# An edge sort that keeps half of its keys in PSUM between stages

**Profiler page.** How to read it: one execution, slowest core, us unless ns; L and a number is a source line. 1 busy time by engine, 2 the same in 40 slices (tenths; PEclk the granted TensorE clock), 3 DMA queues, 4 the chain that set the end, 5 groups by cost and what they waited for, 6 DMA issues and landing times.

```text
span 9375.4 us, 182807 instructions
## 1 busy us (share of the span) xinstructions
PE 6694.5 (71%) x41106; PEld 5248.2 (56%) x41106; DVE 5348.5 (57%) x9645; ACT 5841.1 (62%) x16681; POOL 6821.2 (73%) x7038
## 2 busy tenths in 40 slices
PE   6778787786677777777667777777767555555555
PEld 5666666665566666666556666666644333333333
DVE  4777777775587666677546555555555333333334
ACT  3666666664466666555535666666656777777776
POOL 4777777776777777777777777777764777777775
PEclk8999999998899999999989999999998777777777
DMA  6555566654455555565545665566556222222222
GB/s 146 162 163 160 161 164 159 157 164 119 125 156 150 154 151 153 151 149 148 145 125 151 168 158 165 165 160 156 163 171 220 54 54 54 54 54 54 54 54 67
DMA packets 897431, 1252.02 MB, mean 134 GB/s; under 512 B 187690, under 2 KB 604714, under 8 KB 896380
## 3 DMA queue, kind: packets, MB, share of 16 engines
q1 hardware_dynamic: 656660, 785.18, 27.2%
q0 software_dynamic: 224992, 461.63, 22.1%
q10 hardware_dynamic: 15408, 0.88, 0.1%
HBM read 824.72 MB, written 424.03 MB: 133 GB/s over the span
## 4 chain that ended last, share of the span: by engine, by line
POOL 41%; issue 24%; DMA 13%; PE 9%; ACT 4%; ACTq 3%; POOLq 3%; DVE 2%; SPq 0%; DVEq 0%
POOL agg L907 33%; DMA agg<-tab_b,idx_all 8%; PE ps L1274 7%; POOL work L964 6%; DMA work<-z_tab,work 4%; ACT agg L1391 3%; POOLq L900 2%; POOL work L879 2%; ACTq L1376 2%; DVE tab_a L2234 1%; PE ps L1250 1%; ACTq L1391 1%; PE ps L1251 1%; ACT agg L1323 0%; ACT tab_a L1491 0%
## 5 line engine op out<-in xcount | busy, mean ns | idle before, releaser
L907 POOL DMA_INDIRECT agg<-tab_b,idx_all x4992 | 4885.3, 979 | 1640.5 <-issue 1221.2
L1025 PE MATMUL ps<-tab_a 128*128 128x128 f32 x20544 | 3076.0, 284 | 1.7 <-issue 1.7
L1025 PEld LDWEIGHTS ps<-tab_a 128*128 128x128 f32 x20544 | 2867.2, 202 | 1.9 <-issue 1.8
L1391 ACT ACTIVATE agg<-agg 128x128 f32 x5136 | 1165.8, 297 | 2409.3 <-POOLq L893 2322.0
L1023 PE MATMUL ps<-ident,agg 128*128 128x128 f32 x5136 | 1475.4, 287 | 1494.4 <-ACT agg L1391 1419.2
L1754 DVE TENSOR_TENSOR_SCAN agg<-agg,ps 128x512 f32<-128x512 bf16 x1284 | 1639.1, 1277 | 1092.6 <-PE ps L1032 1088.0
L964 POOL DMA_INDIRECT work<-z_tab,work x1708 | 1611.9, 944 | 576.0 <-issue 453.1
L1274 PE MATMUL ps<-tab_a,work 128*128 128x256 f32 x3416 | 1226.4, 522 | 916.0 <-DMA work<-z_tab,work 646.4
L1023 PEld LDWEIGHTS ps<-ident,agg 128*128 128x128 f32 x5136 | 752.1, 146 | 1722.7 <-issue 1612.4
L1380 ACT ACTIVATE tab_a<-tab_a 128x256 f32 x5136 | 1702.5, 404 | 21.0 <-issue 12.2
L1274 PEld LDWEIGHTS ps<-tab_a,work 128*128 128x128 f32 x3416 | 841.0, 258 | 1301.9 <-DVE tab_a L2234 1108.5
(11 more groups left out here) (273 smaller groups left out, 3200.6 us busy)
## 6 DMA issues: line engine op xcount, KB each, us to landing
agg<-row_two SPq DMA_DIRECT2D x1284, 256.0 KB
scan_rows<-agg SPq DMA_DIRECT2D x1284, 256.0 KB
agg<-tab_b,idx_all POOLq DMA_INDIRECT x4992
z_tab<-tab_a SPq DMA_DIRECT2D x84, 512.0 KB, 3.6
work<-z_tab,work POOLq DMA_INDIRECT x1708, 2.5
tab_b<-work SPq DMA_DIRECT2D x42, 448.0 KB, 3.1
work<-in_x SPq DMA_DIRECT2D x26, 448.0 KB
z_tab<-work SPq DMA_DIRECT2D x14, 512.0 KB, 3.8
```

What stands on the lines that cost most here:

```text
L907: g.indirect_dma_start(ring[:, to:to + P], None, tab_b, bass.IndirectOffsetOnAxis(ap=idx_all[:, c:c + 1], axis=0)).then_inc(s_rows[G % HG] ...
L1025: last = mm(to, tabs[at.s][:, t, h * P:(h + 1) * P], hot_t[at.s][:, h, t * P:(t + 1) * P], start=False, stop=(h == 1))
L1391: last = a_(rows[s][:, t, :], ring[:, bass.ds(slot[t], P)], ACT.Copy)
```

**Old kernel.**

- time before, median of 3 runs: 9370.25 us (9369.47 to 9374.9)
- span of the profiled execution: 9375.4 us
- sort stages on VectorE, first and last start: 2478 and 4491 us
- busy over the whole span: PE, DVE, ACT, POOL: 71%, 57%, 62%, 73%
- busy from 2478 to 4491 us: PE, DVE, ACT, POOL: 1534, 1435, 1206, 1552 us of 2013
- stages with two directions (L1835, L1836): 220 instructions of 128x512, median 676 and 687 ns
- stages with one direction (L1840, L1841): 232 instructions of 128x1024, median 1201 and 1218 ns
- copies back from PSUM (L1851, L1855): 56 instructions of 128x512, median 666 ns

**Reference program.**

```python
def _edge_conv(x, src, dst, W1, b1, W2, b2, n_nodes):
    xi = x[dst]
    xj = x[src]
    m = jnp.concatenate([xi, xj - xi], axis=-1)
    h = jax.nn.relu(m @ W1 + b1) @ W2 + b2
    agg = jax.ops.segment_max(h, dst, num_segments=n_nodes)
    return jnp.where(jnp.isfinite(agg), agg, 0.0)
...
x = _layernorm(x + _L0_gnn_ref(x, edge_index, ...), axis=-1)      # three _edge_conv
...
row = src + n * rel
deg = jax.ops.segment_sum(ones, row, num_segments=r * n)
msg = node_emb[dst] * (1.0 / deg)[row][:, None]
agg = jax.ops.segment_sum(msg, row, num_segments=r * n).reshape(r, n, e)
out = jax.nn.relu(jnp.einsum('rij,rnj->ni', weights, agg))
x = _layernorm(x + out, axis=-1)
```

**Modification.** A stage that is followed by a further stage of the same run (`split_after`: its distance j is above 0) now leaves the first half of its result in the SBUF buffer and the second half in PSUM banks 6 and 7 (`hi_half`, 1024 columns), so placed that the two operands of every comparison of the next stage lie one in each. The next stage then takes one operand from SBUF and one from PSUM. A stage between two others has four instructions of 512 columns for two of 1024 (with two directions, eight of 256 for four of 512); because the PSUM half is rewritten in place, it is written in two parts, each behind a wait on the new semaphore `s_half` for the instructions that read it. The first stage of a run reads SBUF alone, in quarters, and writes to both; the last (j = 0) reads both and writes SBUF. Of the 171 comparing stages 23 are the first of a run, 123 lie between, 23 are the last, and 2 are runs of a single stage and are as before. The sign stage, the transposes and the places of the stages in the schedule are as before.

```diff
--- before.py
+++ after.py
@@ -270,6 +270,7 @@
         masks = a.cut(7 * P).rearrange("p (b q) -> p b q", q=P)
         sign_c = a.cut(1)
         odd_i = a.cut(1, I32)
+        hi_half = flat[:, 6 * 512:6 * 512 + SC // 2]
         sort_i = [ap.bitcast(I32) for ap in sort_b]
         bits = sort_i[1][:, 0:(7 + 1) * P].rearrange("p (b q) -> p b q", q=P)
         lane_i = sort_i[1][:, (7 + 1) * P:(7 + 2) * P]
@@ -423,6 +424,7 @@
         s_kin = sem("s_kin")
         s_key = sem("s_key")
         s_sort = sem("s_sort")
+        s_half = sem("s_half")
         s_stp = sem("s_stp")
         s_sev = sem("s_sev")
         s_keys = sem("s_keys")
@@ -510,6 +512,15 @@
         WHEN, SORT_END = stage_times()
         TURN_BODY = {WHEN[u] // LG: n for n, u in enumerate(TURNS)}
         assert SORT_END + 2 < NL
+
+        def split_after(u):
+
+            kind, phase, j = STAGES[u]
+            return kind in ("pair", "up") and j > 0
+
+        def split_before(u):
+
+            return u > 0 and split_after(u - 1)
 
         def plain_before(u):
             return sum(1 for row in STAGES[:u] if row[0] != "turn")
@@ -1814,6 +1825,8 @@
                     v.tensor_tensor(sort_i[0][0:ROWS, 0:COLS], src_i[0:ROWS, :], typ_i[0:ROWS, :], ALU.bitwise_or
                                     ).then_inc(s_key, 1)
 
+            halved = [0]
+
             def sort_stage(u):
 
                 kind, phase, j = STAGES[u]
@@ -1825,20 +1838,57 @@
                 else:
                     dve.wait_ge(s_sort, plain_before(u))
                 if kind == "sign":
-                    last = v.tensor_scalar(to, of, sign_c, None, ALU.mult)
-                elif kind == "pair":
-                    split = lambda ap: ap.rearrange("p (m d q t s) -> p m d q t s", d=2, t=2, s=1 << j,
-                                                    q=1 << (phase - 1 - j))
-                    a_, b_ = split(of), split(to)
-                    for d in range(2):
+                    v.tensor_scalar(to, of, sign_c, None, ALU.mult).then_inc(s_sort, 1)
+                    return
+
+
+                ways = 2 if kind == "pair" else 1
+                from_halves = split_before(u)
+                to_halves = split_after(u)
+                s = 1 << (j - 1) if j > 0 else 1
+                q = 1 << (phase - 1 - j) if kind == "pair" else 1
+
+                def halves(buf):
+                    view = lambda ap: ap.rearrange("p (m d q t s) -> p m d q t s", d=ways, q=q, t=2, s=s)
+                    return view(buf[:, 0:SC // 2]), view(hi_half)
+
+                whole = lambda ap: ap.rearrange("p (m d q t r) -> p m d q t r", d=ways, q=q, t=2, r=1 << j)
+                quarters = lambda ap: ap.rearrange("p (m d q t w s) -> p m d q t w s", d=ways, q=q, t=2, w=2, s=s)
+                last = None
+                if not from_halves and not to_halves:
+                    a_, b_ = whole(of), whole(to)
+                    for d in range(ways):
                         one, two_ = a_[:, :, d, :, 0, :], a_[:, :, d, :, 1, :]
                         v.tensor_tensor(b_[:, :, d, :, d, :], one, two_, ALU.min)
                         last = v.tensor_tensor(b_[:, :, d, :, 1 - d, :], one, two_, ALU.max)
+                elif not from_halves:
+                    a_ = quarters(of)
+                    for w, b_ in enumerate(halves(to)):
+                        for d in range(ways):
+                            one, two_ = a_[:, :, d, :, 0, w, :], a_[:, :, d, :, 1, w, :]
+                            v.tensor_tensor(b_[:, :, d, :, d, :], one, two_, ALU.min)
+                            last = v.tensor_tensor(b_[:, :, d, :, 1 - d, :], one, two_, ALU.max)
+                elif to_halves:
+                    lo, hi = halves(of)
+                    near, far = halves(to)
+                    for d in range(ways):
+                        one, two_ = lo[:, :, d, :, 0, :], hi[:, :, d, :, 0, :]
+                        v.tensor_tensor(near[:, :, d, :, d, :], one, two_, ALU.min)
+                        last = v.tensor_tensor(near[:, :, d, :, 1 - d, :], one, two_, ALU.max)
+                    for t in range(2):
+                        last.then_inc(s_half, 1)
+                        halved[0] += 1
+                        dve.wait_ge(s_half, halved[0])
+                        for d in range(ways):
+                            one, two_ = lo[:, :, d, :, 1, :], hi[:, :, d, :, 1, :]
+                            last = v.tensor_tensor(far[:, :, d, :, t, :], one, two_, ALU.min if t == d else ALU.max)
                 else:
-                    split = lambda ap: ap.rearrange("p (m t s) -> p m t s", t=2, s=1 << j)
-                    a_, b_ = split(of), split(to)
-                    v.tensor_tensor(b_[:, :, 0, :], a_[:, :, 0, :], a_[:, :, 1, :], ALU.min)
-                    last = v.tensor_tensor(b_[:, :, 1, :], a_[:, :, 0, :], a_[:, :, 1, :], ALU.max)
+                    view = lambda ap: ap.rearrange("p (m d q) -> p m d q", d=ways, q=q)
+                    lo, hi, b_ = view(of[:, 0:SC // 2]), view(hi_half), whole(to)
+                    for d in range(ways):
+                        one, two_ = lo[:, :, d, :], hi[:, :, d, :]
+                        v.tensor_tensor(b_[:, :, d, :, d, 0], one, two_, ALU.min)
+                        last = v.tensor_tensor(b_[:, :, d, :, 1 - d, 0], one, two_, ALU.max)
                 last.then_inc(s_sort, 1)
 
             def evict_keys(u, r):
```

**Outcome.** Faster: a run takes 1.1% less time than it did.

| | before | after |
|---|---|---|
| median of 4 runs | 9372.58 us (9369.47 to 9375.27) | 9260.15 us (9254.6 to 9266.54) |
| ratio | | 0.9885, 95% interval 0.9872 to 0.9898 |
| span of the profiled execution | 9375.4 us | 9264.7 us |

With a fourth run the median of the kernel before is 9372.58 us. The gain lies in the sort: its last comparing instruction starts at 4491.3 us before and at 4387.1 us after, 104 us earlier.

The account below looks back on a forecast made before the run. The prediction took GpSimd's gathers to bound the kernel in the sort: about 115 of 135 us held time released, less a fifth for waits behind VectorE, about 90 us gained. It forecast 9280 us, range 9245 to 9345.

Parts of the forecast that it names:

- The bound: In the sort GpSimd sets the pace: a gather takes 0.944 us, the next begins 0.30 us later; VectorE is busy 71%.
- the pace of layer three: Gathers in the sort would come every 1.281 us, as in layer three without a sort, not every 1.341: about 90 us.
- The size of the release: In the sort 146 of 171 compare stages pair SBUF with PSUM and hold no gather: about 115 of 135 us.
- one copy back from PSUM: A gather that began inside an eviction with one PSUM operand took 0.94 us, so such operands would not hold gathers.
- The cost on VectorE: Compare stages of the sort grow from 2.3 to 2.8 us: 70 us of VectorE time over 146 stages, mostly absorbed.
- waits behind VectorE: In the sort GpSimd would wait for longer VectorE stages: a fifth off the gain, leaving about 90 us.
- The rival: In steps with a stage VectorE sets the pace, its 70 us lands on the path: about 9440 us; chance of slower 0.08.

**Why the prediction was right, and where its account was short.**

**The cause of the gain.** The kernel became 112 us faster (9372.58 to 9260.15 us) because most of VectorE's comparing instructions now have one operand in PSUM, and such an instruction does not hold GpSimd's gathers, which set the pace while VectorE sorts. A gather takes 0.944 us by the median; what it takes beyond that is called held time here. Held time in the sort fell from 135.5 to 16.3 us, by 119 us. In all kernels run the time follows it: 68.7 us held by the same stages with both halves in SBUF, 64 us faster than the kernel before; 32.7 us held where only the stages with one direction use PSUM, 104 us faster; 115.7 us held with halved instructions alone, 20 us faster; 50.9 us held with halved instructions and two waits, 85 us faster; 74.0 us held with whole instructions and one wait, 64 us faster; 18.5 us held in a repeat of the change on another chip, 122 us faster. With unused VectorE work added to the change it is 25.1 us held and 99 us faster where that work has a PSUM operand, 68.8 us held and 62 us faster where it has none. Each microsecond of held time that goes is about a microsecond of the kernel.

**The bound: right.** The prediction took GpSimd as the limit, at 0.944 us a gather and 0.30 us between two, and forecast the pace of layer three, 1.281 us a gather. It became 1.267.

**The size of the release: right.** It expected 146 of 171 stages to stop holding gathers and so 115 us of 135 to go; 119 went. The 16 us left lie on the first and single stages of the runs, which read SBUF alone, but for one gather held 0.6 us beside the sign stage; four gathers that lasted through several instructions there have 11.5 us of them. That an operand in PSUM frees the gathers was inferred from one copy back from PSUM, a thin base, and it held: in the change 306 gathers began inside a comparing instruction with one operand in SBUF and one in PSUM, and none took longer than 0.961 us. Two whole instructions added in each of 66 steps of the sort, without a wait between them, cost 44 us of held time more with both operands in SBUF than with one in PSUM.

**The cost on VectorE: mis-sized.** The prediction took 25 us off its 115 for waits behind VectorE, a fifth by its words. A stage between two others with one direction takes 2.63 us, against 2.8 forecast and 2.25 before (3917.18 to 3919.43), and GpSimd's waits in the sort grew by 11 us only, from 460.7 to 471.3. These 14 us are the larger part of the 20 us by which the forecast was too slow; 4 us are held time that went beyond the 115, and the few that remain are not traced. Even 149 us of further VectorE work in the sort, with a PSUM operand, left the kernel only 13 to 23 us slower than the change (99 us below the kernel before, where the change was 112 and, on another chip, 122 us below). The rival, VectorE's time on the path and 9440 us, did not come.

**What the account left out.** The prediction counted the halved instructions and the waits inside a stage as cost alone. The runs show that without PSUM they release gathers too. A gather that meets a comparing instruction on SBUF alone waits to a boundary between two instructions, and where the instructions follow without a gap it can be passed over at the boundary; at a wait on a semaphore it gets in. The kernel before with one such wait in each stage and nothing else gains 64 us (ratio 0.9939, 0.9922 to 0.9956), and with halved instructions and two waits 85 us (0.9913, 0.9897 to 0.993), seven tenths of the 122 us that the change gained on the same chip. Halved instructions without waits gain 20 us. The PSUM operand is worth 37 us more than the best of these, and 58 us more than the change's own stages with both halves in SBUF (122 against 64 us, on two chips).

These are other ways to the same time, not parts of a sum, since each removes holds that another would have removed. With the PSUM operand the waits and halves were not needed for the release: the added pairs of whole instructions with a PSUM operand and no wait between them held none of the 120 gathers that began inside them, while the same pairs on SBUF alone held 58 of 116. The change with its PSUM half and without its waits was not run. How a waiting gather gets in isn't seen in a trace; shown is that the gaps end the holds.

**What to carry to other kernels.**

Where GpSimd's indirect transfers set the pace, look at the longest of them, not at the median, and set their ends against VectorE's instructions: ends at a fixed distance behind their starts (here 0.9 us) show that the two engines meet. First put a wait into a run of back-to-back VectorE instructions with two SBUF operands, which alone gave 64 us here; then move one operand to PSUM if a bank is idle: the change, which has both, gained 112 and 122 us on two chips. A change that alters placement, width and waits at once needs each of them tried alone before its gain is put down to one.

**What the runs showed of the hardware that was not expected.**

- A gather that waits for VectorE is not served at every boundary between instructions. In four back-to-back instructions of 0.67 to 0.69 us one gather was passed over three times and took 3.34 us, and in eight short ones, a first stage of the change, one was passed over seven times and took 5.28 us; a wait of VectorE on its own last instruction, which moves the next start from 0.08 us before the end of the last to 0.03 us behind it, cut such cases from 29 to 1. The Trainium skill ("SBUF — State Buffer", "SBUF: two separate sides") says that the pair of SBUF ports which VectorE and GpSimd share is held for the whole instruction and the other engine fully blocks; the holds to the next boundary agree with it, and the holds over two to eight instructions go beyond it.
- Where the gather begins seems to decide which ones are passed over. In the stages with one direction of the kernel before 20 gathers took over 3 us, and all began between 0.05 us ahead of and 0.07 us behind the start of the first instruction; of the 66 that began later inside it, 56 were held but none was passed over. Why is open.
- Only a gather's beginning is sensitive: in the kernel before 46 gathers began 0.15 to 0.9 us ahead of the first instruction of a stage with one direction and overlapped it; none was held (the one at 3911.68 us, 0.74 us ahead, took 0.94 us).
- The place of the output doesn't matter for this: comparing instructions from SBUF to PSUM held gathers too (1.04 us at 2653.46 us, 1.29 us at 4128.61 us), and one from SBUF and PSUM to SBUF did not.
